# Two transformer layers with mixtures of experts: the key-stack transfers of each batch issued by ScalarE, the query-stack transfers by SyncE

**Trace summary.** One profiled execution on the slowest core, in us unless ns is written; L12 is line 12 of the kernel. 1 busy time (PEld: TensorE's weight loads), 2 busy tenths in 40 slices (PEclk: granted clock), 3 DMA queues, 4 the chain that ended last, 5 costly groups with the idle time before them and its releaser, 6 DMA issues.

```text
span 719.6 us, 12004 instructions
## 1 busy us (share of the span) xinstructions
PE 615.0 (85%) x3825; PEld 386.3 (54%) x3825; DVE 480.9 (67%) x1275; ACT 392.1 (54%) x866; POOL 328.5 (46%) x363
## 2 busy tenths in 40 slices
PE   8988889994996698578989699988789899799975
PEld 5656469894986597466426269723133324342332
DVE  4478867812652345448885684488999675779896
ACT  3453237973754376235868467657666367456520
POOL 5113685244455654560474551154845454235633
PEclk9999999998898699779999799999999699999998
DMA  8200426584696595494628468512330434522021
GB/s 341 82 1 2 143 93 205 185 277 140 228 300 205 181 302 196 155 307 132 212 84 237 142 196 267 204 34 77 110 89 1 144 95 153 158 79 55 15 59 29
DMA packets 47805, 106.41 MB, mean 148 GB/s; under 512 B 7824, under 2 KB 22992, under 8 KB 46208
## 3 DMA queue, kind: packets, MB, share of 16 engines
q1 hardware_dynamic: 42192, 94.82, 41.0%
q0 software_dynamic: 5120, 10.50, 4.7%
q10 hardware_dynamic: 432, 0.34, 0.2%
HBM read 80.26 MB, written 25.17 MB: 147 GB/s over the span
## 4 chain that ended last, share of the span: by engine, by line
PE 26%; DVE 19%; POOL 18%; DMA 18%; issue 11%; SPq 5%; ACT 2%; ACTq 0%; DVEq 0%; POOLq 0%
POOL slots_in L692 8%; POOL bufb L705 6%; DMA bufb<-slots_out,bufb 6%; DMA slots_in<-bufb 6%; DVE mxs L1204 4%; PE PS L1509 4%; PE PS L1613 3%; DMA bufb<-in_experts_dram 3%; PE PS L1544 3%; PE PS L1560 2%; PE PS L1517 2%; PE PS L1570 2%; POOL slots_in L728 2%; PE PS L1357 2%; SPq L564 2%
## 5 line engine op out<-in xcount | busy, mean ns | idle before, releaser
L1204 DVE TENSOR_REDUCE mxs<-PS 128x2 f32<-128x1024 f32 x128 | 151.8, 1219 | 45.4 <-PE PS L1544 45.1
L893 ACT ACTIVATE bufa<-PS 128x512 f32<-128x512 f32 x256 | 140.5, 602 | 69.9 <-PE PS L1560 60.5
L852 ACT ACTIVATE bufb<-PS,bufb 128x128 f32<-128x128 f32 x368 | 103.1, 378 | 76.9 <-PE PS L1509 76.4
L1509 PE MATMUL PS<-bufb 128*128 128x128 f32 x736 | 103.3, 291 | 23.2 <-DMA bufb<-in_experts_dram 20.6
L1509 PEld LDWEIGHTS PS<-bufb 128*128 128x128 f32 x736 | 95.5, 204 | 34.5 <-issue 24.3
L692 POOL DMA_INDIRECT slots_in<-bufb x64 | 64.6, 1009 | 79.9 <-DVE bufb L1150 38.1
L1517 PE MATMUL PS<-bufb 128*128 128x128 f32 x736 | 95.4, 277 | 2.7 <-ACT bufb L852 2.6
L1560 PE MATMUL PS<-stk 108*128 108x512 bf16 x256 | 87.1, 399 | 11.3 <-ACT bufa L893 8.5
L705 POOL DMA_INDIRECT bufb<-slots_out,bufb x64 | 62.0, 968 | 70.8 <-DMA bufb<-slots_out,bufb 39.2
L1544 PE MATMUL PS<-stk 96*128 96x512 bf16 x256 | 81.1, 405 | 15.1 <-DVE mxs L1204 6.4
L1517 PEld LDWEIGHTS PS<-bufb 128*128 128x128 f32 x736 | 89.0, 192 | 5.7 <-ACT bufb L852 4.1
(11 more groups left out here) (292 smaller groups left out, 961.5 us busy)
## 6 DMA issues: line engine op xcount, KB each, us to landing
bufb<-in_experts_dram SPq DMA_DIRECT2D x92, 514.0 KB, 4.8
stk<-split SPq DMA_DIRECT2D x96, 128.0 KB, 2.8
slots_out<-bufb SPq DMA_DIRECT2D x30, 256.0 KB, 3.5
bufb<-slots_in SPq DMA_DIRECT2D x25, 256.0 KB, 4.6
split<-terms SPq DMA_DIRECT2D x8, 768.0 KB, 3.9
slots_in<-hb SPq DMA_DIRECT2D x2, 1536.0 KB, 9.5
X<-in_x_dram SPq DMA_DIRECT2D x4, 512.0 KB, 6.5
out_dram<-X SPq DMA_DIRECT2D x6, 256.0 KB, 3.5
```

Source lines behind the costliest of these rows:

```text
L852: last = nc.scalar.activation(hs[:, n % HR, fc, :], ps[:, P * fc:P * fc + P], ACT.Gelu_apprx_tanh, bias=ws[:, n % WR, F + fc:F + fc + 1])
L893: nc.scalar.activation(probs[:, i % PR, j, :], psum("s2", i, j), ACT.Exp, scale=DH1 ** -0.5)\
L1204: nc.vector.tensor_reduce(mxs[:, gr % 2, 2 * j:2 * j + 2, h], psum("s1", i, j).rearrange("p (c n) -> p c n", c=2), axis=AX.X, op=ALU.max)\
L1509: last = nc.tensor.matmul(ps[:, P * fc:P * fc + P], ws[:, n % WR, P * fc:P * fc + P], xq[:, q % 2, P * x:P * x + P], start=True, stop=True)
```

**Timings so far.**

| what | us |
|---|---|
| time before, median of 3 | 722.08 (721.91 to 724.85) |
| the profiled execution's own time | 721.35 |
| its span in the profile | 719.6 |
| TensorE, busy | 615.0 |
| VectorE, busy | 480.9 |
| ScalarE, busy | 392.1 |
| GpSimd, busy | 328.5 |

**Task.**

```python
q = (xn @ Wq + bq).reshape(B, S, H, dk).transpose(0, 2, 1, 3)     # H = 8, dk = 16
k = (xn @ Wk + bk).reshape(B, S, H, dk).transpose(0, 2, 1, 3)
v = (xn @ Wv + bv).reshape(B, S, H, D).transpose(0, 2, 1, 3)
scores = jnp.einsum('bhsd,bhtd->bhst', q, k) / jnp.sqrt(dk)
p = jax.nn.softmax(scores, axis=-1)
att = jnp.einsum('bhst,bhtd->bhsd', p, v)
...
# layer 0: linear attention, then 8 experts of width 512, two per token
# layer 1: the attention above, then one of 8 expert matrices per token
```

**Modification.** SyncE issued twelve transfers for each batch, query and key terms by turns. Now its `cst` issues the six of the query stack. A new step `csk` in ScalarE's order issues the six of the key stack, behind the same two conditions: the terms are in HBM, and the scores of batch i-2 are done. Both add to the same semaphore, for which the first scores of the batch wait. Sources, targets and sizes are as before, and so is the rest of ScalarE's order.

```diff
@@ ACT's order (each token is kind.i.j) @@
-        ... bh.2.13 by.2.2 cpq.1.0 bh.2.14 bh.2.15
-        bxt.2.5 ... ctr.1.0 mt.0.0 by.2.4 ex.0.0 ...
+        ... bh.2.13 csk.0.0 by.2.2 cpq.1.0 bh.2.14 bh.2.15
+        bxt.2.5 ... ctr.1.0 mt.0.0 csk.1.0 by.2.4 ex.0.0 ...
+        ex.8.1 ex.8.2 csk.2.0 pvo.1.0 ex.8.3 cpq.3.0 ...
+        ... ex.15.3 csk.3.0 bh.3.4 ...
+        ... ex.25.0 ex.25.1 csk.4.0 ex.25.2 ...
+        ... ex.31.3 mt.8.0 csk.5.0 pvo.7.0 ex.32.0 ...
+        ... ex.39.3 csk.6.0 ex.40.0 ...
+        ... ex.47.3 csk.7.0 mt.12.0 pvo.11.0 ex.48.0 ...
...
@@ SyncE, kind "cst" @@
                     def rows(t, j):
                         return split[t, j].rearrange("(i h) n -> i h n", h=H1)
-                    for at, (j, k) in enumerate(TERMS):
+                    for at, (j, _) in enumerate(TERMS):
                         eng.dma_start(qst[i % 2][at:KS:6, :, :], rows(0, j)).then_inc(s_in[i % 2], 16)
-                        eng.dma_start(kst[i % 2][at:KS:6, :, :], rows(1, k)).then_inc(s_in[i % 2], 16)
...
@@ ScalarE, new kind "csk" @@
+                if kind == "csk":
+                    a.wait_ge(t_out, 16 * (i + 1))
+                    if i >= 2:
+                        a.wait_ge(c_s2x, 32 * (i - 1))
+                    for at, (_, k) in enumerate(TERMS):
+                        a.dma_start(kst[i % 2][at:KS:6, :, :], split[1, k].rearrange("(i h) n -> i h n", h=H1))\
+                            .then_inc(s_in[i % 2], 16)
```

More of the change, by code:

```diff
@@ L143 @@
         bxt.2.1 bh.1.22 bh.2.0 by.1.5 bh.2.1 bh.2.2 bh.2.3 ctr.0.0 btr.3.0 bh.2.4 bh.2.5 by.2.0 bh.2.6 blg.3.0 bh.2.7 bxt.2.2
-        cpq.0.0 bh.2.8 bh.2.9 by.2.1 bxt.2.3 bh.2.10 bgt.3.0 bh.2.11 bh.2.12 bxt.2.4 bh.2.13 by.2.2 cpq.1.0 bh.2.14 bh.2.15
-        bxt.2.5 bh.2.16 bh.2.17 bh.2.18 by.2.3 bh.2.19 bh.2.20 ctr.1.0 mt.0.0 by.2.4 ex.0.0 ex.0.1 ex.0.2 bh.2.21 bh.2.22 ex.0.3
+        cpq.0.0 bh.2.8 bh.2.9 by.2.1 bxt.2.3 bh.2.10 bgt.3.0 bh.2.11 bh.2.12 bxt.2.4 bh.2.13 csk.0.0 by.2.2 cpq.1.0 bh.2.14 bh.2.15
+        bxt.2.5 bh.2.16 bh.2.17 bh.2.18 by.2.3 bh.2.19 bh.2.20 ctr.1.0 mt.0.0 csk.1.0 by.2.4 ex.0.0 ex.0.1 ex.0.2 bh.2.21 bh.2.22 ex.0.3
         ex.1.0 ex.1.1 ex.1.2 by.2.5 ex.1.3 ex.2.0 ex.2.1 ex.2.2 ex.2.3 ex.3.0 mt.1.0 ex.3.1 ex.3.2 ex.3.3 cpq.2.0 ex.4.0 ex.4.1
         ex.4.2 ex.4.3 pvo.0.0 ex.5.0 ex.5.1 ex.5.2 ex.5.3 ex.6.0 ex.6.1 ex.6.2 ex.6.3 ex.7.0 mt.2.0 ex.7.1 ex.7.2 ex.7.3 ex.8.0
-        ex.8.1 ex.8.2 pvo.1.0 ex.8.3 cpq.3.0 ex.9.0 ex.9.1 ex.9.2 ex.9.3 ex.10.0 ex.10.1 ex.10.2 bxt.3.0 bh.3.0 bh.3.1 bh.3.2
+        ex.8.1 ex.8.2 csk.2.0 pvo.1.0 ex.8.3 cpq.3.0 ex.9.0 ex.9.1 ex.9.2 ex.9.3 ex.10.0 ex.10.1 ex.10.2 bxt.3.0 bh.3.0 bh.3.1 bh.3.2
         bh.3.3 ex.10.3 mt.3.0 ex.11.0 by.3.0 bxt.3.1 ex.11.1 ex.11.2 bxt.3.2 ex.11.3 ex.12.0 ex.12.1 ex.12.2 ex.12.3 pvo.2.0
-        ex.13.0 ex.13.1 ex.13.2 ex.13.3 ex.14.0 ex.14.1 ex.14.2 ex.14.3 ex.15.0 ex.15.1 ex.15.2 ex.15.3 bh.3.4 bh.3.5 bh.3.6
+        ex.13.0 ex.13.1 ex.13.2 ex.13.3 ex.14.0 ex.14.1 ex.14.2 ex.14.3 ex.15.0 ex.15.1 ex.15.2 ex.15.3 csk.3.0 bh.3.4 bh.3.5 bh.3.6
         bh.3.7 bh.3.8 bxt.3.3 by.3.1 bh.3.9 bh.3.10 mt.4.0 bh.3.11 ctr.2.0 bh.3.12 bh.3.13 by.3.2 bh.3.14 bh.3.15 cpq.4.0
@@ L154 @@
         ex.19.2 ex.19.3 ex.20.0 ex.20.1 ex.20.2 ex.20.3 ex.21.0 mt.7.0 ex.21.1 ex.21.2 pvo.4.0 ex.21.3 ex.22.0 ex.22.1 ex.22.2
-        ex.22.3 ex.23.0 ex.23.1 ex.23.2 ex.23.3 ex.24.0 ex.24.1 pvo.5.0 ex.24.2 ex.24.3 ex.25.0 ex.25.1 ex.25.2 ex.25.3 ex.26.0
+        ex.22.3 ex.23.0 ex.23.1 ex.23.2 ex.23.3 ex.24.0 ex.24.1 pvo.5.0 ex.24.2 ex.24.3 ex.25.0 ex.25.1 csk.4.0 ex.25.2 ex.25.3 ex.26.0
         ex.26.1 ex.26.2 ex.26.3 ex.27.0 ex.27.1 ex.27.2 ex.27.3 ex.28.0 ex.28.1 ex.28.2 ex.28.3 pvo.6.0 ex.29.0 ex.29.1 ex.29.2
-        ex.29.3 ex.30.0 ex.30.1 ex.30.2 ex.30.3 ex.31.0 ex.31.1 ex.31.2 ex.31.3 mt.8.0 pvo.7.0 ex.32.0 ex.32.1 ex.32.2 ex.32.3
+        ex.29.3 ex.30.0 ex.30.1 ex.30.2 ex.30.3 ex.31.0 ex.31.1 ex.31.2 ex.31.3 mt.8.0 csk.5.0 pvo.7.0 ex.32.0 ex.32.1 ex.32.2 ex.32.3
         ex.33.0 ex.33.1 ctr.3.0 ex.33.2 ex.33.3 ex.34.0 ex.34.1 ex.34.2 ex.34.3 dtr.0.0 ex.35.0 ex.35.1 ex.35.2 mt.9.0 ex.35.3
         ex.36.0 ex.36.1 ex.36.2 ex.36.3 ex.37.0 pvo.8.0 ex.37.1 ex.37.2 ex.37.3 cpq.6.0 ex.38.0 ex.38.1 ex.38.2 ex.38.3 dtr.1.0
-        ex.39.0 mt.10.0 ex.39.1 ex.39.2 ex.39.3 ex.40.0 ex.40.1 ex.40.2 pvo.9.0 ex.40.3 ex.41.0 ex.41.1 ex.41.2 ex.41.3 ex.42.0
+        ex.39.0 mt.10.0 ex.39.1 ex.39.2 ex.39.3 csk.6.0 ex.40.0 ex.40.1 ex.40.2 pvo.9.0 ex.40.3 ex.41.0 ex.41.1 ex.41.2 ex.41.3 ex.42.0
         ex.42.1 ex.42.2 ex.42.3 ex.43.0 mt.11.0 ex.43.1 ex.43.2 ex.43.3 cpq.7.0 ex.44.0 pvo.10.0 ex.44.1 ex.44.2 ex.44.3 ex.45.0
-        ex.45.1 ex.45.2 ex.45.3 ex.46.0 ex.46.1 ex.46.2 ex.46.3 ex.47.0 ex.47.1 ex.47.2 ex.47.3 mt.12.0 pvo.11.0 ex.48.0 ex.48.1
+        ex.45.1 ex.45.2 ex.45.3 ex.46.0 ex.46.1 ex.46.2 ex.46.3 ex.47.0 ex.47.1 ex.47.2 ex.47.3 csk.7.0 mt.12.0 pvo.11.0 ex.48.0 ex.48.1
         ex.48.2 ex.48.3 rxt.0.0 ex.49.0 ex.49.1 rxt.0.1 rdx.0.0 ex.49.2 ex.49.3 rdx.0.1 ex.50.0 ex.50.1 ex.50.2 rxt.0.2 rxt.0.3
```

**After the run.** New time over old: 1.0098, so slower.

| | us |
|---|---|
| kernel before, median of 26 runs | 722.0 |
| changed kernel, median of 26 runs | 729.8 |
| ratio | 1.0098, 95% interval 1.0074 to 1.0121 |

The changed kernel is slower by 0.98%, about 7.1 us. The ratio compares the executions in the fast state alone; the medians of all 26 lie 7.8 us apart. Single executions of either kernel scatter by about 10 us, so a trace is read here for what happens in a stage, and the ratios for what it is worth. The profiled execution of the changed kernel took 736.9 us, more than any of the 26 timed ones, and its span is 735.1 us; its whole 15.5 us over the span of before are not the change's.

A forecast was written before the change was run, and what follows sets the result against it. Fixed engine orders, with the chain of waits passing among SyncE's queue, TensorE, ScalarE, VectorE and GpSimd, were to bound it. Terms -3.8 + 2.4 + 2 + 0 + 1.5 + 1 = +3.1 us on 722.1 gave 725.0 us, range 720 to 731.

The forecast's parts named there:

- An issue costs ScalarE what it costs SyncE: At all eight batches: six stack issues, 0.59 us each and 3.8 us with short steps, move to ScalarE at the same price.
- Batch 0 gives 3.8 us: At batch 0 the next expert weights leave SyncE 3.8 us sooner and ScalarE's keys land no later: -3.8 us.
- Batch 1 costs 2.4 us: ScalarE's issues stand just ahead of batch 1's first exponentials, where it had 1.24 us idle: +2.4 us.
- Batch 5 costs 2 us: Batch 5's issues stand among exponentials with gaps of about 0.4 us, next to chain work: +2 of 3.8 us.
- Batch 6 costs nothing: Batch 6's issues fit ScalarE's 4.74 us of idle time that ends at 571.49 us: 0.
- Batches 2, 3 and 4 cost 1 us together: ScalarE is late by up to 3.8 us where gathers, weights or VectorE end the waits: +1 us together.
- Batches 0 to 6 together: The forecast's terms for every batch but batch 7, taken together: +1.6 us.
- Batch 7 costs 1.5 us: ScalarE waits for batch 7's terms, mask copy 4.9 us late; SyncE freed and ScalarE's idle time leave +1.5 us.
- SyncE, free earlier at batch 7, was to soften this: At batch 7 SyncE is freed while ScalarE issues, one reason the 4.9 us delay was put at only +1.5 us.
- The other side: The weights' 3.8 us survive and idle time swallows ScalarE's lateness at every batch but batch 1: about 720 us.

**Why the forecast had the right direction and put the size too low.**

The forecast was about +3 us (725 us), within 720 to 731 us; measured were +0.98%, about 7.1 us (729.8 us). The main cause of the loss is what ScalarE does for the six key transfers of the last batch, batch 7: it waits for the terms and then issues for 4 us, ahead of that point's mask copy, for which TensorE's next scores wait. With batch 7's transfers alone moved the kernel was slower by 0.78% (0.49 to 1.06%), 5.6 us of the 7.1, and TensorE stood 6.74 us ahead of those scores, 0.46 us before.

Step by step:

- **An issue costs ScalarE what it costs SyncE, about 0.6 us.** Right: 0.61 us against 0.59 us. But ScalarE's queue takes up its issues while instructions ahead of them still run, so at batches 0 and 1 part of the 3.8 us was hidden, and the gap was 2.7 to 2.8 us. At batches 5 and 7 nearly all of it counted.
- **Batch 0 gives 3.8 us, for the expert weights leave SyncE earlier.** This was the gain side of the sum, and most of it failed. The weights did leave earlier. But in the two traces with batch 0 moved in which their transfer is on the chain it took 9.8 and 10.0 us, and in the five others with this batch as before, the kernel before among them, 6.0 to 7.2 us; ScalarE's keys came in beside it. From the first expert matmul of the stretch to the one behind the weights it was 12.0 to 14.3 us in the three traces with the batch moved and 14.0 to 15.3 us in the five without, about 1 us less by their means. The Trainium skill ("DMA: Bandwidth & Descriptors", section "Issuing engines are not separate DMA queues") says that transfers started by different engines run on the same 16 DMA engines and interleave, so that a second issuer saves only issue time; the longer transfers agree with it.
- **Batch 1 costs 2.4 us.** The delay was there and then vanished. Between the first and second mask copies the three traces with batch 1 on ScalarE show 20.9 to 22.0 us, the five without 18.6 to 18.7 us. Between the second and third they show 13.3 to 13.4 us against 15.8 to 16.3 us: all of it was given back in two of the three, and most in the third.
- **Batch 5 costs 2 us.** About right: between the ninth and tenth mask copies 21.0 to 22.0 us against 18.7 to 18.8 us. The six issues are on the chain there.
- **Batch 6 costs nothing.** About right: the exponential behind its issues comes 6.0 to 7.0 us after the mask copy in the three traces with the issues and 5.4 to 6.9 us in the five without.
- **Batches 2, 3 and 4 cost 1 us together.** Their issues leave gaps of 2.8 to 3.4 us on ScalarE; what reaches the end wasn't measured apart.
- **Batches 0 to 6 together** were put at +1.6 us by these terms, and with batch 7 alone put back on SyncE the kernel was slower by 0.28% (-0.10 to 0.67%), about 2 us. That the two agree is luck in part: the weights' gain was put about 2.7 us too high (3.8 against about 1.1 us), and the 2.4 us of batch 1 didn't last.
- **Batch 7 costs 1.5 us.** This term was mis-sized, by far the largest miss: it measured 5.6 us (0.49 to 1.06%, so 3.5 to 7.6 us). Its pieces were foreseen: the mask copy was to come 4.9 us late, and counted from the store of the terms it came 5.2 us later than before with batch 7 alone moved and 4.9 us later in the changed kernel. What failed is the slack behind it: ScalarE's idle time and an earlier SyncE were to swallow 3.4 of the 4.9 us. In the traces they swallow 1.5 to 2 us, and by the middle of the ratio nothing.
- **SyncE, free earlier at batch 7, was to soften this.** The gain exists: with batch 7's keys left out altogether, the first weights of the last routed part left 10.3 us after the terms' store, against 14.2 us before, and the kernel's ratio was 0.9971 (0.9939 to 1.0004). But with the keys on ScalarE it was 17.7 us, since these loads wait for buffers that ScalarE and TensorE have to empty first. A late ScalarE turned SyncE's 3.8 us gain into a loss of 3.5 us.
- **The other side, a time of about 720 us,** needed the weights' gain to last and every delay but one to be swallowed. Neither held.

So the direction was right, for reasons that were right in kind, and the measured time lies inside the range by the range's width; the sum missed more than half of the loss.

What at batch 7 costs was taken apart in two steps. With the wait alone, and no issues, the ratio was 1.0009 (0.9972 to 1.0046): no cost is seen. With the wait followed by 3.17 us of copies in place of the issues the kernel was slower by 0.43% (0.04 to 0.82%), 3.1 us. So time that ScalarE spends there reaches the end even where nothing is moved to another queue. That issues cost more than equal time filled with copies isn't shown; the two intervals overlap.

The stretch from the store of batch 7's terms to the end, with the scatter ahead of it left out, agrees in the main. Each line is one trace:

| kernel | mask copy after the store, us | store to end, us |
|---|---|---|
| before | 2.7 | 119.9 |
| the wait alone | 3.9 | 120.7 |
| the wait and the copies | 7.0 | 123.0 |
| batch 7 alone moved | 8.0 | 123.5 |
| the changed kernel | 7.6 | 123.3 |
| batch 7's step later in the order | 1.2 | 119.0 |
| batches 0 to 6 moved | 1.2 | 118.8 |
| batch 7's keys left out | 1.4 | 114.8 |

A later mask copy goes with a later end. But in these traces the terms landed 1.2 to 6.2 us after ScalarE could have used them, also in kernels that differ in nothing ahead of that point, so their distances hold to about 1 us only: for batch 7 alone they show 3.6 us against the kernel before and 4.5 to 4.7 us against the two traces with the mask copy at 1.2 us, where the ratio shows 5.6 (3.5 to 7.6) us. In the changed kernel's trace 3.4 of the 15.5 us over before lie in this stretch.

TensorE's clock changes along with it. In the 30 us after the store the granted clock was 1.00 before and with the wait alone, 0.89 with batch 7 alone moved, and 0.77 in the changed kernel and with wait and copies. With batch 7 alone moved it was 1.00 until 607.15 us, 0.90 in the next 4 us, in which TensorE had no work at all, and then 0.50 (1.2 of 2.4 GHz) for 4 us and 0.75 for 4 us. In the two at 0.77 it stood at about half already in the first 4 us, behind 4 us in which TensorE had been busy for 1.6. Part of the loss may be this lower clock; no run sets it apart from ScalarE's lateness.

Moving the step 14 places later in ScalarE's order, where no wait is left, didn't help: that kernel was slower than before by 1.36% (0.88 to 1.84%), in six executions. In its trace ScalarE's gap is only 2.80 us, but the keys come later, and TensorE waits 1.15 us for a stack transfer ahead of batch 7's first scores. That trace is of its fastest run and is no longer than before behind the store of the terms (119.0 us); why the typical runs came out no better than the change as made stays open.

What the batches 0 to 6 are worth together isn't settled either. Of their delays the one around batch 5 is seen to stay: from the ninth mask copy to the store of batch 7's terms it was 75.9 to 77.6 us in the three traces with batches 5 and 6 moved and 73.0 to 74.8 us in the five without.

**What to carry to other kernels.**

Moving issues to another engine moves their time into that engine's order, about 0.6 us a transfer here. Ask what waits for the engine's next instruction: where another engine's next work hangs on it, as TensorE's scores hang on the mask copy here, six issues behind a wait cost 3.5 to 7.6 us. Before an idle gap is set against such a delay, look whether it lies behind the delay on the same chain. Placing the issues later isn't safe either, if what they fetch is then late. A load that leaves its queue earlier may take longer, if other transfers are now in flight beside it.

**What the runs showed of the hardware.**

- ScalarE's queue runs ahead of its arithmetic: at batch 0 the six issues stand behind four activations in its order. The first issue began at 308.33 us, beside the first of the four (308.32 us) and before the other three (308.58 and 309.08 us); of 3.8 us of issuing 2.74 us showed as idle time.
- The same 514 KB load of expert weights, next in SyncE's queue behind batch 0's stack transfers, took 6.0 to 7.2 us in five traces with one queue at work on the stacks and 9.8 and 10.0 us in two traces with two queues.
- The median from issue to landing of a 128 KB stack transfer was 2.8 us before and 4.6 us (SyncE's) and 4.4 us (ScalarE's) in the changed kernel's trace, but these medians scatter from execution to execution: with the step only placed later they were 2.9 and 3.2 us, and with batch 7's keys left out, on one queue, 4.2 us. That two queues lengthen each other's small transfers isn't shown by them.
- Single executions of the same kernel scatter by about 10 us here (717.1 to 725.9 us before, 721.8 to 733.6 us after). Distances between two landmarks of one trace were steady to 0.1 us in some stretches where whole spans weren't (18.6 to 18.7 us between the first two mask copies in five traces).
